# A two-layer state-space and mixture-of-experts kernel: order of the sorting scatters, choice of the base tiles kept on chip, place of the first weight gathers, and length of the expert lanes

### Which function is being tuned?

```python
xn = _layernorm(x)
# a linear scan over time
lam = sigmoid(exp(log_lambda)); h = lam * h + (1.0 - lam) * (xn_t @ b_w.T + b_b)
attn = h_all @ c_w.T + c_b
# 16 experts, 4 chosen for each token, within 2 of 4 groups
weights, indices = _gate(xt, gate_w)
c = zeros((T, 16)).at[arange(T)[:, None], indices].add(weights)
h1 = einsum('td,edi->tei', xt, w1); h3 = einsum('td,edi->tei', xt, w3)
y = einsum('tei,eid,te->td', silu(h1) * h3, w2, c)
# a shared expert that every token passes
z = silu(xt @ ws1) * (xt @ ws3) @ ws2
x = x + attn + y + z
```

### Which lines change?

The sorting scatters begin at step 8 of the first half of the shared expert, not at step 2, run at three, three, two a step, and wait for the row indices alone; all 64 are issued before the second half starts, and the 15 of the padding come after. The one-hot tiles that invert the sorting are built in another order, so that their last product comes before the second half. The base tiles kept on chip are 10 to 15 instead of 1, 3, 5, 7, 9 and 11, and the tiles 0 to 9 are stored. The gathers of lanes 0 and 1 are issued three tiles earlier; the first gather of lane 2 is issued at tile 12 of the second half, and the other three first gathers of lanes 2 and 3 among the blocks 0 to 2 of the experts. The lanes are 21, 21, 19 and 18 blocks long instead of 20, 20, 20 and 19. Buffers at the end are moved accordingly.

```diff
--- before.py
+++ after.py
@@ -18,13 +18,16 @@
 LANES, LROWS = 4, 20
 NB = 79
 NE = 16
-SEQ = [0, 1, 0, 1] + [0, 1, 2, 3] * 18 + [2, 3, 2]
-BLK = [ln * LROWS + SEQ[:n].count(ln) for n, ln in enumerate(SEQ)]
+SEQ = [0, 1, 0, 1] + [0, 1, 2, 3] * 18 + [0, 1, 2]
+START = (0, 21, 42, 61)
+BLK = [START[ln] + SEQ[:n].count(ln) for n, ln in enumerate(SEQ)]
 LAST = {n: max((m for m in range(n) if SEQ[m] == SEQ[n]), default=None) for n in range(NB)}
 LAST_OF = [max(n for n in range(NB) if SEQ[n] == ln) for ln in range(4)]
-XSLOT = [0, 1, 2, 3, 4, 5, 6, 7, 0, 1, 2, 3, 6, 7, 1, 0]
-KEPT = (1, 3, 5, 7, 9, 11)
-ORDER = KEPT + (0, 2, 4, 6, 8, 10, 12, 13, 14, 15)
+XSLOT = [0, 1, 2, 3, 4, 5, 6, 7, 0, 1, 2, 3, 6, 7, 2, 3]
+KEPT = (10, 11, 12, 13, 14, 15)
+ORDER = KEPT + tuple(range(10))
+ONEHOT = {3: (0,), 4: (1,), 5: (2,), 6: (3, 4), 7: (5,), 8: (6, 7), 9: (8,), 10: (9, 10), 11: (11,), 12: (12,), 13: (13,),
+          14: (14,), 15: (15,)}
 NEXT = {m: n for n, m in LAST.items() if m is not None}
 BIG = 65536.0
 
@@ -238,9 +241,9 @@
         ye = [sb(f"ye{i}", 122 + 2 * i if i < 3 else 193.5, 1024) for i in range(4)]
 
 
-        rw = [sb(f"rw{i}", (96, 104, 112, 136, 144, 152, 160, 168)[i], 4096) for i in range(8)]
-        bt_at = {blk: 32 + 4 * (blk // 2) for blk in KEPT}
-        bt_at.update({0: 0, 2: 4, 4: 8, 6: 12, 8: 16, 10: 20, 12: 128, 13: 132, 14: 187.5, 15: 24})
+        rw = [sb(f"rw{i}", (16, 128, 136, 144, 152, 160, 168, 24)[i], 4096) for i in range(8)]
+        bt_at = {blk: 32 + 4 * i for i, blk in enumerate(KEPT)}
+        bt_at.update({blk: 96 + 4 * blk if blk < 6 else 4 * blk - 24 for blk in range(10)})
         bt = [sb(f"bt{i}", bt_at[i], 1024, F32) for i in range(16)]
 
         PS = [ctx.enter_context(nc.psum_tensor(f"ps{i}", [128, 512], F32)) for i in range(8)]
@@ -462,7 +465,7 @@
                 e.wait_ge(dv.s, dv.at("tables"))
                 xz_load(6)
                 xz_load(7)
-                free = {1: (None, 9), 2: (0, 8), 3: (None, 11), 4: (2, 10), 7: (None, 13), 8: (6, 12), 9: (None, 14), 10: (8, 15)}
+                free = {2: (0, 8), 3: (1, 9), 4: (2, 10), 5: (3, 11), 8: (6, 12), 9: (7, 13), 10: (None, 14), 11: (None, 15)}
                 for blk in range(16):
                     e.wait_ge(dv.s, dv.at("base", blk, 1))
                     if blk not in KEPT:
@@ -486,18 +489,14 @@
                 for n in range(4, NB):
                     e.wait_ge(pe.s, pe.at("xgt", n - 4))
                     rows_in(n)
-                for ln in range(2):
-                    e.wait_ge(ac.s, ac.at("ye", LAST_OF[ln]))
-                    e.wait_ge(dv.s, dv.at("ye", LAST_OF[ln]))
-                    for blk in ((0, 2, 4, 6, 8, 10), (12, 13))[ln]:
+                for ln in (3, 0):
+                    e.wait_ge(pe.s, pe.at("y", LAST_OF[ln]))
+                    for blk in (range(6, 10), (), (), range(6))[ln]:
                         bt_load(blk)
-                e.wait_ge(pe.s, pe.at("y", NB - 1))
-                bt_load(14)
-                bt_load(15)
                 for i, blk in enumerate(ORDER):
                     e.wait_ge(dv.s, dv.at("out", i, 1))
                     ots.up(e.dma_start(out=out[blk * 128:(blk + 1) * 128, :], in_=bt[blk][:, :]), blk)
-                e.wait_ge(ots.s, ots.at(15))
+                e.wait_ge(ots.s, ots.at(ORDER[-1]))
 
 
             @block.gpsimd
@@ -654,48 +653,52 @@
                         in_=kx[blk % 3][:, :], in_offset=None), blk, k)
 
                 po.up(e.memset(zrow[:, :], 0.0), "zrow")
-                e.wait_ge(dv.s, dv.at("pads"))
-                e.wait_ge(po.s, po.at("zrow"))
+                e.wait_ge(dv.s, dv.at("gidx"))
                 done = 0
-                for m in range(2, 32):
+                for m in range(8, 32):
                     e.wait_ge(pe.s, pe.at("sh1", m))
-                    for _ in range(2):
+                    for _ in range(2 + (m % 3 != 2)):
                         sort_rows(done)
                         done += 1
                 e.wait_ge(pe.s, pe.at("sh3", 31))
                 e.wait_ge(dv.s, dv.at("widx"))
                 e.wait_ge(cxl.s, cxl.at(len(pieces) - 1))
                 weights13(0)
+                e.wait_ge(dv.s, dv.at("pads"))
+                e.wait_ge(po.s, po.at("zrow"))
                 for blk in range(16):
                     e.wait_ge(pe.s, pe.at("zsh", blk, 1))
                     for _ in range(2):
                         if done < 79:
                             sort_rows(done)
                             done += 1
+                    if blk == 3:
+                        weights13(1)
                     if blk == 6:
-                        weights13(1)
+                        weights2(0)
                     if blk == 9:
-                        weights2(0)
+                        weights2(1)
                     if blk == 12:
-                        weights2(1)
-                e.wait_ge(dv.s, dv.at("tables"))
-                weights13(6)
-                weights2(6)
-                weights13(7)
-                for blk in (14, 15):
-                    e.wait_ge(*stored(blk))
-                weights2(7)
+                        e.wait_ge(dv.s, dv.at("tables"))
+                        weights13(6)
                 for n in range(NB):
                     if n in NEXT:
                         weights13(NEXT[n])
                     if n - 1 in NEXT:
                         weights2(NEXT[n - 1])
+                    if n == 0:
+                        weights13(7)
+                    if n == 1:
+                        weights2(6)
+                    if n == 2:
+                        for blk in (8, 9):
+                            e.wait_ge(*stored(blk))
+                        weights2(7)
                     if n:
                         rows_out(n - 1)
                     if n in (8, 16, 24, 32):
                         if n == 8:
-                            for blk in (12, 13):
-                                e.wait_ge(*stored(blk))
+                            e.wait_ge(dv.s, dv.at("base", 15, 1))
                         j = n // 8 - 1
                         cast_load(cwl, cw[j // 2][:, j % 2 * 2048:(j % 2 + 1) * 2048], dI["cw"][:, j * 2048:(j + 1) * 2048], j)
                 rows_out(NB - 1)
@@ -884,7 +887,7 @@
                         e.wait_ge(yds[n % 4].s, yds[n % 4].at(n - 4))
                     ac.up(e.activation(ye[n % 4][:, 0:512], PS[6][:, :], AF.Copy, scale=wrow[:, b:b + 1]), "ye", n)
 
-                e.wait_ge(*stored(10))
+                e.wait_ge(dv.s, dv.at("base", 14, 1))
                 for n in range(NB):
                     e.wait_ge(pe.s, pe.at("h1", n))
                     if n >= 2:
@@ -1436,9 +1439,10 @@
                     dv.up(e.tensor_scalar(ex, ex, 15.0, None, OP.min), "bmin")
                     dv.up(e.memset(df, 0.0), "df0")
                     settle()
-                    l3 = lambda ap: ap.rearrange("p (a b) -> p a b", b=LROWS)
-                    dv.up(e.tensor_tensor(l3(df)[:, :, 1:LROWS], l3(ex)[:, :, 1:LROWS], l3(ex)[:, :, 0:LROWS - 1],
-                                          OP.is_equal), "same")
+                    dv.up(e.tensor_tensor(df[:, 1:80], ex[:, 1:80], ex[:, 0:79], OP.is_equal), "same")
+                    settle()
+                    for b in START[1:]:
+                        dv.up(e.memset(df[:, b:b + 1], 0.0), "lane", b)
                     settle()
                     dv.up(e.tensor_scalar(ex, ex, 128.0, vec[:, PIX:PIX + 1], OP.mult, OP.add), "wrowf")
                     settle()
@@ -1483,26 +1487,28 @@
                 scan(6)
                 shared(1)
                 scan(7)
-                for b in range(16):
-                    if b:
-                        shared(2 * b)
-                    if b >= 2:
-                        onehots(b - 2)
-                    if b:
-                        shared(2 * b + 1)
-                    if b == 0:
+                for b in range(1, 16):
+                    ohs = ONEHOT.get(b, ())
+                    shared(2 * b)
+                    if b == 1:
                         starts()
+                    if b == 2:
+                        row_of(2)
+                        row_of(3)
+                    if ohs:
+                        onehots(ohs[0])
+                    shared(2 * b + 1)
+                    for o in ohs[1:]:
+                        onehots(o)
+                    if b == 1:
                         row_of(0)
                         row_of(1)
-                    if b == 1:
-                        row_of(2)
-                        row_of(3)
+                    if b == 2:
                         split()
+                    if b == 3:
                         pad_rows()
                     if b == 9:
                         block_experts()
-                onehots(14)
-                onehots(15)
                 tables()
 
                 e.wait_ge(cbl.s, cbl.at(0))
@@ -1967,9 +1972,10 @@
```

(11 more changed lines are left out.)

### What did one profiled run look like?

One profiled execution on the slowest core, in us unless ns is written; L12 is line 12 of the kernel. 1 busy time (PEld: TensorE's weight loads), 2 busy tenths in 40 slices (PEclk: granted clock), 3 DMA queues, 4 the chain that ended last, 5 costly groups with the idle time before them and its releaser, 6 DMA issues.

```text
span 1933.2 us, 29043 instructions; the slowest of 8 cores (1909.7 to 1933.2 us)
## 1 busy us (share of the span) xinstructions
PE 1823.9 (94%) x9533; PEld 864.7 (45%) x9533; DVE 919.8 (48%) x1664; ACT 413.3 (21%) x638; POOL 499.9 (26%) x614
## 2 busy tenths in 40 slices
PE   5989999999999899999999998996599999999899
PEld 2534444444444344444444443442255555555443
DVE  5375555555523455555522694664244444444313
ACT  4542222222111222222110421100122222222100
POOL 1134121111100011111100015550355555554300
PEclk9999999999999999999999998997799999999999
DMA  9883599888778588899694636499569687574679
GB/s 233 167 222 120 110 134 124 121 123 120 126 172 167 99 125 121 120 122 120 81 197 115 132 78 220 173 300 258 141 168 275 181 252 182 156 195 126 203 239 316
DMA packets 127471, 320.64 MB, mean 166 GB/s; under 512 B 39068, under 2 KB 39452, under 8 KB 122336
## 3 DMA queue, kind: packets, MB, share of 16 engines
q0 software_dynamic: 73552, 196.54, 55.0%
q1 hardware_dynamic: 43024, 101.28, 16.3%
q10 hardware_dynamic: 10752, 20.97, 3.5%
HBM read 617.33 MB, written 113.77 MB: 378 GB/s over the span
## 4 chain that ended last, share of the span: by engine, by line
PE 85%; DMA 6%; DVE 5%; issue 2%; ACT 1%; DVEq 0%; SPq 0%; POOL 0%; ACTq 0%; POOLq 0%
PE ps L1575 79%; PE ps L1579 3%; DMA based<-xz 3%; PE ps L2005 2%; DMA w13s<-w13d,widx 1%; PE ps L2029 1%; DMA xz<-x1d 1%; DVE ht L1260 1%; DMA xt<-x 0%; PE ps L1853 0%; DMA rw<-yd 0%; PE ps L1588 0%; DVE lnst L936 0%; DMA yd<-ye,sidx 0%; DMA xt1d<-xts 0%
## 5 line engine op out<-in xcount | busy, mean ns | idle before, releaser
L1575 PE MATMUL ps<-xta,strm 128*128 128x512 bf16 x2048 | 485.3, 380 | 1.1 <-DVE xt L1064 1.1
L1575 PE MATMUL ps<-w13s,xgt 128*128 128x512 bf16 x1264 | 302.3, 383 | 28.2 <-DMA w13s<-w13d,widx 27.2
L1575 PEld LDWEIGHTS ps<-xta,strm 128*128 128x128 bf16 x2048 | 200.6, 98 | 243.4 <-issue 3.5
L1182 DVE TENSOR_TENSOR qt<-ps,wbc 128x512 bf16<-128x512 f32 x256 | 177.0, 691 | 199.4 <-PE ps L1579 154.4
L828 ACT ACTIVATE sil<-ps 128x512 bf16<-128x512 f32 x256 | 152.8, 597 | 454.1 <-PE ps L1579 253.1
L1575 PE MATMUL ps<-wds,act 128*128 128x512 bf16 x1024 | 227.2, 379 | 0.0
L546 POOL DMA_DIRECT2D strm<-strm x128 | 68.0, 539 | 532.3 <-PE ps L1575 529.6
L1575 PEld LDWEIGHTS ps<-w13s,xgt 128*128 128x128 bf16 x1264 | 117.3, 98 | 144.6 <-issue 32.7
L1575 PE MATMUL ps<-w2s,aet 128*128 128x512 bf16 x632 | 149.3, 379 | 1.4 <-DVE aet L1559 1.4
L1575 PEld LDWEIGHTS ps<-wds,act 128*128 128x128 bf16 x1024 | 98.9, 98 | 115.2
L1187 DVE TENSOR_TENSOR mt<-qt,sil 128x512 bf16<-128x512 bf16 x256 | 108.9, 425 | 63.7 <-DVE qt L1182 33.6
(11 more groups left out here) (256 smaller groups left out, 1957.6 us busy)
## 6 DMA issues: line engine op xcount, KB each, us to landing
strm<-strm POOLq DMA_DIRECT2D x128, 304.0 KB, 7.8
w13d<-w POOLq DMA_DIRECT2D x64, 512.0 KB, 11.5
xg<-xsd SPq DMA_DIRECT2D x79, 256.0 KB
rw<-yd ACTq DMA_DIRECT2D x16, 1024.0 KB, 24.1
xt<-x SPq DMA_DIRECT2D x22, 512.0 KB, 18.4
xf<-xad SPq DMA_DIRECT2D x16, 512.0 KB, 5.0
wds<-wd POOLq DMA_DIRECT2D x32, 256.0 KB, 10.7
x1d<-xf SPq DMA_DIRECT2D x16, 512.0 KB, 6.9
```

Source lines behind the costliest of these rows:

```text
L1182: dv.up(e.tensor_tensor(qt[s][:, :], PS[2 + b][:, :], wbc[s][:, t], OP.mult), f"q{s + 1}", u, g)
L1575: return e.matmul(dst, lhsT, rhs, start=start, stop=stop)
```

### How long did it take before?

| | before |
|---|---|
| median of 3 runs | 1930.09 us |
| profiled execution, its own time | 1934.79 us |
| its span on the slowest core | 1933.2 us |
| spans of the 8 cores | 1909.7 to 1933.2 us |
| TensorE matmuls busy | 1823.9 us, 94% |
| VectorE busy | 919.8 us, 48% |
| GpSimd busy | 499.9 us, 26% |
| software DMA queue (GpSimd's), share of 16 engines | 55.0% |
| granted TensorE clock, mean of core 3 | 0.979 |

### Did it help?

| | before | after |
|---|---|---|
| median of 15 executions each, side by side | 1933.37 us | 1940.01 us |
| profiled execution, its own time | 1934.79 us | 1941.25 us |
| its span on the slowest core | 1933.2 us (core 3) | 1939.7 us (core 6) |
| spans of the 8 cores | 1909.7 to 1933.2 us | 1907.6 to 1939.7 us |
| mean of the 8 spans | 1925.0 us | 1917.1 us |

What follows compares the result with a forecast made beforehand. The prediction took TensorE to set the time, held up by transfers where the change acts. From 1930 us it took 19 for the weight wait, 0 for the base tiles and 3 for the clock: 1908 us, range 1893 to 1924.

Steps and rivals of the forecast that it cites:

- the 22 us forecast: Whole kernel, summed from core 3's rows: 19 us off for the expert-weight wait and 3 us for the clock, from 1930.
- The lanes' new lengths shift the other weight wait ... either way: Expert blocks: the changed lane lengths move a second wait for weights, 5.9 of 27.2 us, in either direction.
- The weight wait of 21.3 us: An expert block's skipped gather queues behind four real ones on GpSimd; moving those was to gain 17 to 20 us.
- The base tiles: Shared expert's second half: x tiles come late, awaiting buffers that stores free; stall of 17.9 us expected to stay near 18.
- The forecast's worst case: Two store-and-load pairs in a row overrun the six tiles' lead; base waits 34 us instead of 18, kernel 1946 us.
- The clock: TensorE's clock: shorter pauses were to give back 2 to 4 us of low clock.

### Why was the prediction wrong?

**The main cause.** The forecast was 1908 us, in a range of 1893 to 1924; the kernel took 1940.01, and the kernel before 1933.37 beside it. The new lane lengths, 21, 21, 19 and 18 blocks, made the expert blocks wait for weights, most of all on core 6. Put into the kernel before with nothing else, they made it 1.0077 times as long (1.0037 to 1.0118) and raised core 6 from 1917.7 to 1945.4 us (some 6 of these lie in the end and may come from base tiles that this kernel then loads later). Taken out of the changed kernel alone, blocks 11 to 39 of core 6 took 172.1 us, as against 197.4 with them, and its time was 1910.4 us. A lane fetches weights only where its expert changes, and where that is depends on where the lane starts. By the packets of the gathers in the traces, core 6 has real gathers in this stretch at blocks 12, 15, 21, 22, 32, 35 and 37 with the old lanes, and at 11, 12, 14, 17, 31, 32, 33 and 34 with the new ones: about as many, but in bunches. Each block has four blocks (23.4 us) for its gather; in the bunch one gather took 29.2 us, the DMA engines' share was 1.01, and TensorE waited at blocks 12 to 14 and 32 to 34. (The positions are those of the reference's routing, held against the times of the packets. They agree on six cores; on cores 3 and 5 they agree once an expert whose token count lies at the edge of a block, two on core 3, fills one block more.)

The other cores bear this out. Count the bunches in blocks 11 to 39, that is the places where three or more real gathers fall within four blocks, and set the length of the stretch beside them:

| core | bunches, before | us | bunches, after | us |
|---|---|---|---|---|
| 0 | 0 | 175.0 | 1 | 175.1 |
| 1 | 0 | 175.0 | 1 | 179.4 |
| 2 | 0 | 169.8 | 2 | 176.6 |
| 3 | 0 | 171.0 | 2 | 188.1 |
| 4 | 0 | 171.8 | 2 | 184.1 |
| 5 | 1 | 180.0 | 2 | 194.6 |
| 6 | 0 | 171.1 | 2 | 197.4 |
| 7 | 0 | 169.7 | 0 | 172.8 |

Core 7 has eight real gathers there instead of six, but never three together, and lost 3.1 us. On core 3 they moved to blocks 12 to 15 and 28 to 30, and its blocks 13 to 16 and 29 to 30 took 1.0 to 4.6 us longer than the 5.9 us of a block that waits for nothing. Not every bunch shows in the length: core 0 has one and lost 0.1 us, as its blocks 33 and 34 took 4.7 us longer, but in the kernel before its block 37 had taken 3.7 us longer.

By the Trainium skill, "DMA: Bandwidth & Descriptors", section "Queues, rings and completion order", each DMA engine takes turns between the queues it has work for, a packet at a time. The rows here do not show single turns; what they show is that a store of a base tile, 512 KB each time, took 18.1, 19.0 and 30.0 us in the chain, while GpSimd's queue and the tile loads and stores shared the engines (48.3% and 40.7% from 1240 to 1340 us on core 6).

**Why the kernel without the new lanes is no faster either.** With the old lanes put back alone, core 6 is no longer the slowest, but the ratio to the kernel before is 1.0003 (0.9974 to 1.0033). Core 5 then sets the time, at 1941.2 us as against 1938.2 before. So the lanes explain why core 6 ends last; that the 22 us forecast do not appear without them has another reason, given below: the sum was made for core 3, and core 5 gained at most 6.2 us in the kernels that leave out the new lanes.

**The step that failed: "The lanes' new lengths shift the other weight wait ... either way".** I took the lanes for a matter of one wait of 5.9 us, and put them into the sum at nothing. That wait did go: it lay at the end of the blocks, where the old order ended in lanes 2, 3, 2 and a lane had two blocks for its gather instead of four, and blocks 60 to 78 took 114.0 us instead of 120.0 on the mean. But the lengths also moved every expert change of every lane, and 10.5 us were lost in blocks 11 to 39 on the mean, 26.3 on core 6. A quiet stretch of the kernel before was taken as if it had to stay quiet.

**The step behind it: one core stood for the chip.** All rows of the sum were those of core 3. On core 3 the changed kernel gained 12.2 us in the profiled executions, of the 22 forecast. The metric is the longest of eight cores whose routing differs, and a change that moves data-dependent work makes another core the slowest.

**The weight wait of 21.3 us: right on core 3, too large for the others.** I gave 17 to 20 us for moving the first gathers of lanes 2 and 3. From block 0 to block 10 core 3 went from 89.7 to 69.5 us, 20.2 less, and the mean of the cores 13.4 less. Core 6 gained 5.6: with the new lanes its block 3 needs a real gather, which now stands behind the first gather of lane 3. Core 5 has the same with the old lanes: with the rest of the change and those lanes it waited 12.8 us for weights there, with the new lanes 4.6 us. The account of the wait was also short of one part. On core 3 of the kernel before (start us, us, engine, line, operation, tiles, idle before):

```profile
1356.23 1.00 POOL L631 DMA_INDIRECT w2s<-w,widx  x1 [12.03 <-DMA based<-xz]
1357.49 0.99 POOL L624 DMA_INDIRECT w13s<-w13d,widx  x1 [0.27 <-issue]
```

The last of the four first gathers waited 12.0 us for the stores of the base tiles 14 and 15, and only behind it could the gather go out that TensorE awaited, the one of block 2. Of the 21.3 us, 4.8 had passed before it was issued, so the wait was in part GpSimd's own and not only the queue's. In the changed kernel the stores in question are those of the tiles 8 and 9, which come earlier.

**The base tiles: the mechanism was right, the size outside the bounds.** I expected the wait for base tiles to stay near 18 us, between 8 and 25, because the early stores now stand one behind the other. On core 3 TensorE waited 25.8 us, and the stage grew by 14.8 us there and by 9.2 on the mean. With the tiles 1, 3, 5, 7, 9 and 11 kept again it took 86.9 instead of 91.8 us on the mean. The forecast's worst case, a wait of 34 us from two store-and-load pairs in a row, was not reached (25.8 us on core 3, 27.9 on core 6). Part of the growth replaced an older wait: on six of eight cores the kernel before waited 14 to 22 us for the sorted rows of block 0, a wait that core 3 did not have and the sum therefore missed.

**The first half of the shared expert was taken as unchanged.** It gained 7.1 us on the mean and 11.2 us on core 3. (A second profile of the kernel before has 127.3 us instead of 128.4 on the mean, and 124.4 instead of 133.0 on core 3, so the mean is the safer number.) Between 1140 and 1210 us core 3 of the kernel before, and then of the changed one:

```profile
1140.00:1210.00 70.00, 60.03 (x266) 0.90 0.69 207
```

```profile
1140.00:1210.00 70.00, 69.88 (x339) 1.00 0.73 221
```

VectorE no longer builds the row indices and the padding's table in one piece, and the scatters begin later; which of this brings the gain was not separated.

**The clock.** I gave 2 to 4 us for shorter pauses. The mean granted clock rose on core 3 from 0.979 to 0.987 and fell on core 6 from 0.985 to 0.978; what either is worth in us was not separated.

**Sum on the mean of the cores**, for the two profiled executions: -7.1 + 9.2 - 13.4 + 10.5 - 0.6 - 6.0 + 0.3, with 0.9 us less ahead of layer 1's shared expert (1122.5 to 1121.6 us), gives -8.0, against -7.9 measured. That is one pair of executions. In a comparison by medians, on another chip, the mean of the cores is 1926.9 us with the change and 1924.8 before, so a gain on the mean is not shown. What is shown there is that with the old lanes and with the tiles 1, 3, 5, 7, 9 and 11 kept, that is with the new order of the scatters and the new places of the gathers alone, the mean was 12.2 us below the kernel before (1912.6 us); the ratio of the kernel's time was only 0.9971 (0.9939 to 1.0003).

### What carries over to other kernels?

When every core runs its own data, take the sum on each core before trusting it on one, and ask which core would be the slowest afterwards: here core 5, the slowest of the kernel before, went from 1941.5 to 1937.7 us, and core 6 from 1921.6 to 1947.8. Where a prefetch is skipped for repeated data, its cost lies in how the real ones bunch: count, for the real data of each core, how many fall within the lead that one has (three within four blocks cost time on six of eight cores here, two hardly any), and choose the partition by the worst core. A transfer that is moved off one wait should be followed to the next user of the same queue, as with block 3 here.

### What was not expected of the hardware?

With all 16 DMA engines of a core at a share near 1, the bytes moved differed: 299 GB/s in one window of core 6 (1250 to 1290 us), 224 GB/s in the window from 1410 to 1450 us, at a share of 1.01 in both. A full share says that the engines are occupied, not what they deliver.

The end, the same matmuls in all kernels, took between 90 and 103 us by core and kernel: 90.1 us on core 4 of the changed kernel, 103.1 on core 0 with the old lanes and the old kept tiles put back. The slower ends go with kernels that finish the blocks earlier on that core or load base tiles late; which it is stays open.
